# The end of a routed feed-forward attention reordered: fourth quad's scores earlier, outputs spread, GpSimd remainders in chunks, first keys fetched earlier

**Profile.** How to read it: one execution, slowest core, us unless ns; L and a number is a source line. 1 busy time by engine, 2 the same in 40 slices (tenths; PEclk the granted TensorE clock), 3 DMA queues, 4 the chain that set the end, 5 groups by cost and what they waited for, 6 DMA issues and landing times. The chain is left out here.

```text
span 871.6 us, 14174 instructions
## 1 busy us (share of the span) xinstructions
PE 820.1 (94%) x4216; PEld 684.2 (78%) x4216; DVE 578.2 (66%) x1049; ACT 472.4 (54%) x1620; POOL 464.4 (53%) x485
## 2 busy tenths in 40 slices
PE   6999988999999999999999999999987799878997
PEld 5888766888888888888888888888865577766786
DVE  4455456677777777777777777777677587763512
ACT  4555454565565565665655655655653265553431
POOL 2333353564554655654655555555557196544880
PEclk9999998999999999999999999999997799998999
DMA  7566654111111111111011021121024654302520
GB/s 233 201 205 200 198 172 133 37 49 60 36 48 59 38 48 53 35 56 49 34 61 47 27 70 39 34 72 36 12 91 161 207 193 165 138 31 90 193 97 24
DMA packets 49287, 81.37 MB, mean 93 GB/s; under 512 B 4144, under 2 KB 12464, under 8 KB 49264
## 3 DMA queue, kind: packets, MB, share of 16 engines
q1 hardware_dynamic: 48688, 79.25, 27.3%
q0 software_dynamic: 576, 1.84, 0.6%
HBM read 63.77 MB, written 17.30 MB: 93 GB/s over the span
## 5 line engine op out<-in xcount | busy, mean ns | idle before, releaser
L938 ACT ACTIVATE sq_junk<-q_row 128x128 bf16<-128x128 f32 x256 | 76.0, 298 | 151.3 <-DVE q_row L1261 151.3
L845 POOL TENSOR_TENSOR wp_lo<-raw,wp_hi 128x2048 fp32r<-128x2048 f32 (+1 forms) x24 | 104.9, 4384 | 46.1 <-ACT wp_hi L910 45.9
L1008 ACT ACTIVATE p_row<-s_row,neg_max 128x128 f32<-128x128 f32 x256 | 99.9, 391 | 36.7 <-DVE neg_max L1282 36.7
L1661 PE MATMUL b_y<-wo_hi,oT_hi 128*128 128x512 f32 x256 | 108.2, 423 | 1.0 <-DVE oT_lo L1186 1.0
L777 POOL TENSOR_TENSOR p_row<-p_row,p_inv 128x512 f32<-128x512 f32 x64 | 66.6, 1041 | 69.5 <-DVE p_inv L1291 69.5
L1661 PE MATMUL b_q<-wq_hi,xT_hi 128*128 128x512 f32 x248 | 102.7, 414 | 0.0
L1663 PE MATMUL b_y<-wo_hi,oT_lo 128*128 128x512 f32 x256 | 102.0, 398 | 0.0
L1662 PE MATMUL b_y<-wo_lo,oT_hi 128*128 128x512 f32 x256 | 101.8, 398 | 0.0
L1663 PE MATMUL b_q<-wq_hi,xT_lo 128*128 128x512 f32 x248 | 97.4, 393 | 0.0
L1662 PE MATMUL b_q<-wq_lo,xT_hi 128*128 128x512 f32 x248 | 96.8, 391 | 0.0
L735 POOL TENSOR_TENSOR q_rs<-q_ss,eps_head 128x4 f32<-128x4 f32 x64 | 12.9, 202 | 143.0 <-ACT sq_junk L938 143.0
(11 more groups left out here) (301 smaller groups left out, 2273.4 us busy)
## 6 DMA issues: line engine op xcount, KB each, us to landing
cx<-in_ctx_dram SPq DMA_DIRECT2D x16, 256.0 KB, 2.7
raw<-in_L_xattn_Wq_dram SPq DMA_DIRECT2D x16, 256.0 KB, 2.8
raw<-in_L_xattn_Wo_dram SPq DMA_DIRECT2D x16, 256.0 KB, 3.2
v_store<-v_out SPq DMA_DIRECT2D x16, 256.0 KB, 3.4
k_store<-k_out SPq DMA_DIRECT2D x16, 256.0 KB, 2.0
xr<-in_x_dram SPq DMA_DIRECT2D x16, 256.0 KB, 2.7
k_raw<-k_store SPq DMA_DIRECT2D x16, 256.0 KB, 2.6
v_raw<-v_store SPq DMA_DIRECT2D x16, 256.0 KB, 2.8
```

The costliest lines, as they stand in the source:

```text
L845: pool.tensor_tensor(wp_lo[n % NSLOT][:, part, :], raw[RAW_OF[n]][:, part, :], wp_hi[n % NSLOT][:, part, :].bitcast(fp32), ALU.subtract).t ...
L938: sq = act.activation(sq_junk[:, h, :], q_row[:, h, :], ACT.Square, accum_out=q_ss[:, h:h + 1])
L1008: e = act.activation(p_row[:, h, :], s_row[:, h, :], ACT.Exp, bias=neg_max[:, h:h + 1], accum_out=p_sum[:, h:h + 1])
L1661: pe.matmul(dst, left[0], right[0], start=start, stop=False)
```

**Timings so far.**

| | us |
|---|---|
| median of 3 runs (lowest to highest) | 873.27 (870.92 to 874.57) |
| the profiled execution's own time | 873.5 |
| its span, first to last instruction | 871.6 |
| TensorE busy in the span | 820.1 (94%) |
| VectorE, ScalarE, GpSimd busy | 578.2, 472.4, 464.4 |
| mean granted TensorE clock | 0.980 |

**Computes.**

```python
def reference(x, ctx, mask, ...):                    # x: 16 x 128 x 512
    x = x + xattn(layernorm(x), ctx, mask)           # 16 query heads, 4 key/value heads of 128, RMS norms on q and k
    return x + ffn(layernorm(x))

def ffn(h):                                          # seen as B, T, D = 16, 128, 512
    idx = sort(top_k(h @ w_router, 16))              # 16 rows of each batch: 256 rows in all
    sel = h[b, idx]
    a = rms_norm(sel, ln1_w)
    q, k, v = rope(a @ wq + bq), rope(a @ wk + bk), a @ wv + bv      # 16 / 8 / 8 heads of 128
    att = softmax(causal(q @ k.T / sqrt(128)))       # over all 256 chosen rows
    x1 = sel + (att @ v) @ wo
    m  = (silu(rms_norm(x1, ln2_w) @ w_gate) * (rms_norm(x1, ln2_w) @ w_up)) @ w_down
    g  = sigmoid(router scores of sel)
    out[b, idx] = g * (x1 + m) + (1 - g) * sel
```

**Modification.** Seven edits. (1) Quad 3's queries are transposed and its scores computed before quad 2's probabilities are transposed, into banks of their own and into three tiles that are free by then (`proj[0]`, `proj[1]`, `by_cos`). (2) The output products are issued block by block (j), and those of quads 2 and 3 are spread between the other products, in the order (2,0), (3,0), (2,1), (3,1), with the block (2,1) cut in two; `hT` holds quad 2's mixed values. (3) GpSimd's remainders are computed 512 elements a time instead of 1024 or 2048. (4) GpSimd takes the two row roots ahead of the remainder of piece 14, and the base rows are gathered after quad 3's probabilities are transposed, since `by_cos` is in use. (5) The gate factor is computed before the attention's last addition; the copies of `f_W` (`attn_copied`) go, and VectorE reads the bank itself before the MLP loop. (6) The first keys are fetched to `v_lo` right after the last key projection, and split ahead of the last head's weights. (7) The wait for all weight parts moves from `turn_k(15)` to behind `project_q(1)`.

```diff
+        def scores_of(n):
+            return (proj[0], proj[1], by_cos) if n == FQ - 1 else fs
+        def query_banks(n):
+            return (b_q, b_y) if n == FQ - 1 else (f_T, f_T2)
+        def score_banks(n):
+            return (b_q, b_y, f_O) if n == FQ - 1 else (f_S, f_T2, f_T)
...
+        OUTPUTS = [(n, j) for n in range(FQ - 2) for j in range(NJ)]
+        OUTPUTS += [(FQ - 2, 0), (FQ - 1, 0), (FQ - 2, 1), (FQ - 1, 1)]
...
             key_weights_over(sp)
             spread(bq_row[:, 0:W], bq[0:W]).then_inc(first_bias_loaded, 16)
+            sp.wait_ge(k_stored, 16 * (NB - 2))
+            load_first_k()
             store_v(NB - 2)
...
-            load_k(0)
...
 pool: split_low
-                part = slice(0, 2 if n < NSLOT else 4)
-                pool.tensor_tensor(wp_lo[n % NSLOT][:, part, :], raw[RAW_OF[n]][:, part, :], ...
+                for c in range(2 if n < NSLOT else DC):
+                    last = pool.tensor_tensor(wp_lo[n % NSLOT][:, c, :], raw[RAW_OF[n]][:, c, :], ...
...
             pool.wait_ge(f_roped, NJ * (FK + FQ))
+            pool.wait_ge(fp_turned, 3 * FQ)
             for j in range(NJ):
                 pool.indirect_dma_start(base[j][:], ...
-            split_low(P_MLP + 2)
             for j in range(NJ):
                 row_rsqrt(NJ + j)
+            split_low(P_MLP + 2)
             split_low(P_MLP + 3)
...
 act: kv_batch
                     squares(0)
+                    act.wait_ge(k_projected, NB)
+                    k_high(0, v_lo[:].bitcast(fp32))
                 act.wait_ge(head_loaded[par], 32 * nth)
...
 act: the quads
+                if n == FQ - 2:
+                    queries_high(FQ - 1)
+                score_exps(n)
...
+            score_exps(FQ - 1)
+            probs_high(FQ - 2)
+            mixed_high(FQ - 2)
+            split_high(split_early(FQ - 1))
             probs_high(FQ - 1)
             mixed_high(FQ - 1)
-            split_high(P_MLP + 2)
...
+            act.wait_ge(x2_made, 1)
+            row_squares(NJ, x2_row[0][:])
+            split_high(P_MLP + 2)
+            act.wait_ge(attn_done, outputs_until(FQ - 2, NJ - 1))
+            h_high(NJ)
...
 pe: first attention
-            pe.wait_ge(w_hi, 2 * NB)
-            pe.wait_ge(w_lo, 2 * NB)
-
             pe.wait_ge(k_biased, NB)
             turn_k(NB - 1, b_pT)
+            pe.wait_ge(w_lo, 4 * QUAD)
             project_q(1, 0, 1, banks=2)
+            pe.wait_ge(w_lo, 2 * NB)
...
 pe: the quads
+            turn_queries(FQ - 1)
+            attend_out(FQ - 3, 0)
+            score_quad(FQ - 1)
+            attend_out(FQ - 3, 1)
+            turn_probs(FQ - 2)
+            mix_quad(FQ - 2)
             turn_probs(FQ - 1)
+            attend_out(FQ - 2, 0)
             mix_quad(FQ - 1)
-            attend_out(FQ - 1)
+            attend_out(FQ - 2, 1, range(0, 2))
+            attend_out(FQ - 1, 0)
+            attend_out(FQ - 2, 1, range(2, QUAD))
+            attend_out(FQ - 1, 1)
```

More of the change, by code:

```diff
@@ L939, in squares, with k_high @@
                 sq.then_inc(q_squared, 1)
+            def k_high(b, src=k_raw[:]):
+                act.wait_ge(k_loaded, 16 * (b + 1))
+                wait(act, scored, NQUAD * b)
+                copy(kT[:, :, 0, :], src.rearrange("p (g s) -> p g s", g=NKV)).then_inc(kT_hi_done, 1)
             def kv_batch(b, par, nth, first, last):
@@ L1561, in mixed_low, with mask_scores @@
                         ).then_inc(fo_lo_done, 1)
-            for n in range(FQ):
-                if n < FQ - 1:
-                    o = PROJECTIONS.index(("q", n + 1))
+            def mask_scores(n, i):
+                heads, col = SCORE_TILES[i]
+                width = W // heads
+                tile_ = scores_of(n)[i][:].rearrange("p (h t) -> p h t", h=heads)
+                dve.wait_ge(f_scored, 3 * n + i + 1)
+                if n < FQ - 1:
+                    wait(dve, fp_turned, 3 * n)
+                dve.scalar_tensor_tensor(
+                    tile_, score_banks(n)[i][:].rearrange("p (h t) -> p h t", h=heads), SCALE,
+                    causal[:, 2 * P - width:2 * P].unsqueeze(1).to_broadcast([P, heads, width]),
+                    ALU.mult, ALU.add).then_inc(f_masked, 1)
+                dve.wait_ge(f_masked, 3 * n + i + 1)
+                dve.tensor_reduce(f_max[:, n % 2, col:col + heads], tile_,
+                                  AX.X, ALU.max, negate=True).then_inc(f_maxed, 1)
@@ L1622, in _ @@
             h_low(NJ + 1)
-            dve.wait_ge(g_exped, 1)
-            dve.tensor_scalar(g_one[:], g_exp[:], 1.0, None, ALU.add).then_inc(g_made, 1)
-            dve.wait_ge(g_made, 1)
-            dve.reciprocal(gate[:], g_one[:]).then_inc(g_made, 1)
+            dve.wait_ge(g_made, 2)
+            dve.wait_ge(gathered_base, 16 * NJ)
+            for j in range(NJ):
+                dve.wait_ge(x2_made, j + 1)
+                dve.scalar_tensor_tensor(attn_row[j][:], f_W[j][:], gate[:, j:j + 1], base[j][:],
+                                         ALU.mult, ALU.add).then_inc(attn_gated, 1)
             for m in range(FI):
@@ L1641, in _ @@
                         fqT_hi[:, j].rearrange("p h t -> p (h t)")).then_inc(aT_lo_done, 1)
-                if m == 0:
-                    dve.wait_ge(attn_copied, NJ)
-                    dve.wait_ge(g_made, 2)
-                    dve.wait_ge(gathered_base, 16 * NJ)
-                    for j in range(NJ):
-                        dve.scalar_tensor_tensor(attn_row[j][:], attn_row[j][:], gate[:, j:j + 1], base[j][:],
-                                                 ALU.mult, ALU.add).then_inc(attn_gated, 1)
             for j in range(NJ):
@@ L1932, in score_quad @@
                     pe.wait_ge(fk_lo_done, NJ * FK)
-                wait(pe, fp_lo_done, 3 * n)
+                if n < FQ - 1:
+                    wait(pe, fp_lo_done, 3 * n)
+                banks_ = score_banks(n)
                 for h in range(QUAD):
                     g = 2 * n + h // 2
-                    last = product(f_S[:, h * P:(h + 1) * P], (fqT_hi[:, 0, h, :], fqT_lo[:, 0, h, :]),
+                    last = product(banks_[0][:, h * P:(h + 1) * P], (fqT_hi[:, 0, h, :], fqT_lo[:, 0, h, :]),
                                    (fkT_hi[:, g, 0:P], fkT_lo[:, g, 0:P]), True, True)
```

274 lines of the change are left out of this document (152 added, 122 removed).

**Outcome.** The edit saved 1.4% of the run time.

| | before | changed |
|---|---|---|
| median (lowest to highest) | 872.1 (870.12 to 874.57), 4 runs | 859.45 (858.13 to 862.49), 4 runs |
| profiled execution: own time, span | 873.5, 871.6 | 860.05, 858.2 |
| TensorE busy, mean granted clock | 820.1 (94%), 0.980 | 813.9 (95%), 0.987 |

The ratio of the changed kernel to the one before is 0.9858, with a 95% interval of 0.9819 to 0.9898: 12.4 us less, between 8.9 and 15.8. A later run of the same changed kernel beside the one before gave 0.9866 (0.9846 to 0.9886). The forecast was 861.0 us, 12.6 less.

The account below looks back on a forecast made before the run. TensorE, busy 94% of the span, was taken to bound the kernel, so only its idle time and slow stretches could be won. Gains 1.5 + 1.0 + 10.1 = 12.6 off 873.5 gave 860.9, forecast 861.0 us; range 857.5 to 867.0.

Parts of the forecast that it names:

- Part 1: Start of the first attention: transpose and query product no longer wait for the last weights; gain 1.5 us, bounds 0 and 1.7.
- the remainder of the last Wo head ... hidden: Start, VectorE: this remainder ends at 118.7, the value rows at 119.3, before the query product ends at 120.0.
- Part 2: Ranking of the last rows: GpSimd in 512-wide chunks shortens VectorE's wait; gain 1.0 us, bounds -0.6 and +1.2.
- GpSimd's chunks could keep the port between them: Ranking, VectorE's half of piece 2: if GpSimd's four chunks did this, the chunks' gain would be nothing.
- Part 3: End of the feed-forward attention: new order removes or shortens TensorE's waits and the slow gate tile; gain 10.1 us, bounds 4 and 12.
- the root no longer stands behind a remainder: Attention's end: GpSimd's remainder comes after the root; 3.5 us estimated without it, transpose at 784.5 with no wait.
- Rival (a): Clock falls in the new 2.5 us wait before mixing 2, perhaps also the gate's: 863.5 to 866 us; chance 0.20.
- the forecast's own signs of being wrong: Clock 0.50 between 760 and 800, waits before probabilities 2 or 3 or for late remainders, start not 1.5 us earlier.
- Rival (b): With the ranking's wait shortened to 1.9 the clock doesn't fall at 673; up to 2.5 us back, 858.5; chance 0.12.
- (c): Attention's end: fuller ScalarE and VectorE queues eat the overlap, 4 to 5 us go, 865.5; chance 0.09.
- (e): Slower than before: clock falls behind the wait at 763.8 and stays down, 875 us; chance 0.04.
- (d): Change fails at two of three places: start's wait moves to the next transpose, chunks not interrupted; 863.4 us; chance 0.07.

Follow-up runs that it names:

- e5: Changed kernel with GpSimd's remainder of one piece, the first behind the last row roots, subtracted whole again: 865.70 us, ratio to the kernel before 0.9894.
- e6: Changed kernel with the last probabilities copied and split ahead of squaring and weighing the gathered rows: 860.23 us, ratio to the kernel before 0.9847.
- e7: Changed kernel with ScalarE's early copy of the first keys moved behind the last two weight copies: 859.56 us, ratio to the kernel before 0.9827.
- e2: Kernel before with only GpSimd's subtraction in chunks of 512 elements added: ratio to the kernel before 0.9977.
- e3: Changed kernel with the edits of the start undone, new order and chunks kept: 861.42 us, ratio to the kernel before 0.9872.
- e1: Kernel before with only the new order at the end of the feed-forward attention, whole pieces: 867.86 us, ratio to the kernel before 0.9943.
- e4: Changed kernel with the chunks undone, so GpSimd subtracts whole pieces: 867.96 us, ratio to the kernel before 0.9942.
- e8: e1 with GpSimd's piece 14 held back until VectorE has weighed the second rows: 863.99 us, ratio to the kernel before 0.9878.
- e9: e6 with the ranking ahead of VectorE's half of piece 2 and one-hot rows ahead of the rotation: 859.87 us, ratio to the kernel before 0.9836.
- e10: e9 plus e7's edit and quad 2's probabilities copied ahead of quad 3's last exponentials, output products respread: 858.39 us, ratio to the kernel before 0.9827.

**Why the prediction was right, step by step.**

The total was right (12.6 forecast; 12.4 and 11.7 by the two ratios), the third part came within half a microsecond in the first profile, and one attribution was wrong: what the chunks are for. Some of the closeness is luck. By the first profile the three places gave 0.6 + 1.0 + 10.6 = 12.2 us. B and C gave 1.9 more that no edit accounts for and the second profile lacks (there they are 2.0 longer than before), E gave 0.5, and stretches outside the table took 1.1 back.

- **Part 1, -1.5: mis-sized, 0.6.** The first wait went, as forecast. The failing step is "the remainder of the last Wo head ... hidden": it was put at 118.7, with the 0.68 us that it took before. In the changed kernel, taken from the last keys' transpose (117.56 instead of 116.8), it should have ended at 119.5; it ended at 120.96 and the queries' transpose waited for it. Two things had been left out: the queries' bias landed later (VectorE waited 2.02 us for that transfer, and 1.9 to 2.1 in e5, e6 and e7; before, it waited 1.45 us, and for TensorE), which pushed ScalarE's squares and the copies behind them, and GpSimd's `q_nrm` held VectorE (1.53). e7 shows that 0.9 of the 1.5 stands on the place of one 0.6 us copy. With the 0.74 us wait the first scores came at 124.00, against the 122.2 of the forecast's signs; 0.8 of that is the delay ahead of A. How much the bias costs by itself wasn't tried.
- **Part 2, -1.0: right.** D fell by 1.0 to 1.1 in the kernels with chunks (e6 apart). VectorE's half of piece 2 took 2.3 us, as forecast, in the second profile and in e2, e3, e5 and e7. In the first profile it won the start by 0.04 us and took 1.23, and the one-hot instruction stood behind a chunk instead (1.18): a collision that the forecast didn't have, with the same gain in D. A piece costs 5.03 us in chunks where nothing disturbs it, against 5.1 taken. That GpSimd's chunks could keep the port between them is refuted: `hn_row` got in behind the first of eight. The 4.61 us at 802.70, which the forecast put beside the rule on two SBUF inputs, belong to an instruction with one input (`g_exp`), so they are no instance of that rule; e2 shows that it, too, is held by the GpSimd instruction under way, and for one chunk only (1.27).
- **Part 3, -10.1: measured -10.6 (F and G), but not by the order alone.** To the gate product: -7.05 in both profiles of the changed kernel, -6.1 to -6.4 where the clock fell, against -6.7. Mixing 2 waited 2.19 (2.5 forecast), mixing 3 0.41 (0.8), the transposed rows 0, the gate product 1.56 (1.5); the product started at 783.45 against 786.6 - 2.5 = 784.1. Behind it: -3.5 against -2.5 and -0.9.
- **The step that would have failed without the chunks** is "the root no longer stands behind a remainder". The forecast followed the root to TensorE for the first block of rows only. Moving the remainder behind the roots puts it beside the second block's `hn_row`. With whole pieces that costs 3.0 us of the 3.4 behind the gate product (e1, e4, e5 with it, e8 without). So beside the new order the chunks are worth 1 us at the ranking, as forecast, and 3 us here, and the forecast had booked these 3 under the order.
- **Rival (a)**, the clock falls in the new wait, happened in six of the ten profiles with the 2.19 us wait (F of 57.9 to 58.2 instead of 57.2), but costs 0.9 and not 2.5: part of the slow stretch is covered by the waits behind it. It was one of the forecast's own signs of being wrong (a granted clock of 0.50 between 760 and 800; measured, a mean of 0.66 over the five microseconds from mixing 2 on). In e3 it was there (TensorE granted 0.66 from 763 to 768), in the changed kernel's two profiles it was not. The waits that were held against it, "4.2 us" from 761 to 776, are 2.9: 1.2 us of the first lie before 761. **Rival (b)** was right in kind and wrong in place: in the first profile a slow stretch did go, at 655 and not at 673, together with an early gather and not by the change. **(c) and (e)** did not come about; of **(d)** the start's half came about in part (0.74 us of wait moved to the next transpose).
- **Two small slips** change no term of the sum: a block of output products is 12 matmuls of 24, not 24 of 48 (2.75 us is right), and a granted clock of 0.50 costs less than twice the time: a 512-wide matmul follows the last one after 0.43 us (before, 674.03 to 674.46) and after 0.23 at 1.00 (changed kernel, 655.71 to 655.94).

Open: E differs by up to 3.1 us between profiles of the new order (52.97 to 56.10), with slow stretches at other places; no run here tells what decides. With 4 to 5 runs of each, e6 can't be told from the changed kernel by time, and e9 hardly.

**What to carry to other kernels.**

When an order is changed so that a long GpSimd instruction follows a short one, look at which VectorE instruction the short one releases: the two start together, and the long one may win by 0.07 us. Cut it up or hold it back by a wait; e8 shows that one line does as much there as chunks everywhere. And book a gain to an edit only when the kernel without that edit has been timed: the part forecast at 10.1 gave 5.0 us alone, and 11.2 with the chunks, which had been forecast at 1.0.

**What the runs showed of the hardware.**

- The same VectorE instruction (`hn_row`, 128 x 512) took 0.75, 1.77 or 5.03 us, with GpSimd's subtraction absent, in chunks, or whole and 0.07 us ahead.
- The same indirect gather landed 6.1 us after its issue in one profile of the changed kernel and 7.5 in the other (6.1 to 7.5 over all thirteen profiles). With the wait behind it 0.50 us, the clock stayed at 1.00 (stretch 655 to 660 above); with 0.81, before, it was 0.66 there; with 1.71 to 1.99 (e1 to e5, e7, e8, the changed kernel again) the whole next product of twelve matmuls ran at 0.50, and stage C took 7.8 to 7.9 instead of 5.5. Between the two profiles of the changed kernel the transfer landed 1.4 us later and B and C took 3.9 us more; that the first is the whole cause of the second is not shown.
- Taking a wait away doesn't remove a slow stretch: in e6 it came 5 us later, behind the next wait, and in e9 and e10, without the wait for the gather, the last output product ran at 0.62 all the same (behind waits of 0.4 to 0.5 and 1.28 us; in e6 waits of 0.33 and 1.27 left it at 1.00).
